# A recommendation network on one core: gathers without paced waits, and pair products in groups of four samples

## What was changed

GpSimd's program loses the function `pace` and the waits in it. The wait for the buffer (`after(pool, s_ft, ...)`) and that for the indices stay. In the products, a half in groups of four is 16 products of 128 weight columns (four samples padded to 32 features) with 108 columns that move; of the result only the four diagonal blocks are read. A half in pairs is 32 products of 59 weight columns with 54 that move. Before, the first half of each chunk went in fours, the second in pairs, and that of the last chunk sample by sample. Now all but the very last go in fours.

```diff
-        FIRST_PACED = 36
 ...
-            def fill_pace(g):
-
-                if g == 14:
-                    pool.wait_ge(s_wb, 6)
-                if g == 16:
-                    pool.wait_ge(s_h1, B1 // P)
-                if g == 18:
-                    pool.wait_ge(s_ft, LOTS)
-                if g == 20:
-                    pool.wait_ge(s_z, 1)
-                if g == 24:
-                    pool.wait_ge(s_ft, LOTS + 1)
 ...
-            def chunk_pace(c, i):
-
-                lots = HALVES * LOTS * (c + 1)
-                if c == 0 and i == 1:
-                    pool.wait_ge(s_ft, lots + 1)
-                if c > 0 and i == 0:
-                    pool.wait_ge(s_l[2], 2 * c - 1)
-                if c > 0 and i == 1:
-                    pool.wait_ge(s_l[2], 2 * c)
 ...
-                if i == 15:
-                    pool.wait_ge(s_z, 2 * c + 3)
 ...
             def gather_lot(c, h, j):
 
                 after(pool, s_ft, HALVES * LOTS * (c - 1) + LOTS * h + j + 1)
                 for g in range(LOT * j, LOT * j + lot_size(j)):
                     i = h * GATHERS + g
-                    pace(c * HALVES * GATHERS + i)
                     pool.indirect_dma_start(
 ...
-                (quads if h == 0 else sample_pairs if half < HALVES * CHUNKS - 1 else single_samples)(h)
+                quads(h) if half < HALVES * CHUNKS - 1 else single_samples(h)
 
             def quads(h):
 ...
-            def sample_pairs(h):
-
-                for g in range(GROUPS):
-                    for q in range(0, QUADS, 2):
-                        samples = featT[:, h, QUADS * g + q:QUADS * g + q + 2, :]
-                        at = g * GROUP_COLS + q * FEATS
-                        ins = nc.tensor.matmul(
-                            feat[QUAD * q:QUAD * q + PAIR_COLS, at:at + 2 * FEATS].rearrange("n (s m) -> n s m", s=2),
-                            samples.rearrange("d s n -> d (s n)")[:, 0:PAIR_COLS], samples[:, :, 0:FEATS],
-                            start=True, stop=True)
-                ins.then_inc(s_z, 1)
```

## What the kernel has to compute

```python
def mlp(x, Ws, bs):
    for W, b in zip(Ws, bs):
        x = relu(x @ W + b)
    return x

bot_out = mlp(dense_x, [bw0, bw1, bw2], [bb0, bb1, bb2])          # 13 -> 512 -> 256 -> 128
gathered = stack([emb[t][sparse_x[:, t]] for t in range(26)], 1)  # emb: 26 x 6250 x 128
features = concatenate([bot_out[:, None, :], gathered], 1)        # 512 x 27 x 128
Z = einsum('bnd,bmd->bnm', features, features)
x = concatenate([bot_out, Z[:, LI, LJ]], 1)                       # pairs i > j: 512 x 479
return mlp(x, [tw0, ..., tw4], [tb0, ..., tb4])                   # -> 1024 -> 1024 -> 512 -> 256 -> 1
```

## Where the time went without the edit

| | |
|---|---|
| time, median of 3 runs | 188.39 us (187.7 to 188.87) |
| the profiled execution | 187.7 us, its span 185.8 us |
| TensorE matmuls busy | 171.3 us (92%) |
| TensorE weight loads busy | 134.6 us (72%) |
| VectorE, ScalarE busy | 82.2 us (44%), 66.5 us (36%) |
| GpSimd busy | 100.4 us (54%), of which 104 gathers 99.2 us |
| granted TensorE clock | full |

### Profiler output for the unedited kernel

One profiled execution on the slowest core, in us unless ns is written; L12 is line 12 of the kernel. 1 busy time (PEld: TensorE's weight loads), 2 busy tenths in 40 slices (PEclk: granted clock), 3 DMA queues, 4 the chain that ended last, 5 costly groups with the idle time before them and its releaser, 6 DMA issues.

```text
span 185.8 us, 3059 instructions
## 1 busy us (share of the span) xinstructions
PE 171.3 (92%) x1226; PEld 134.6 (72%) x1226; DVE 82.2 (44%) x177; ACT 66.5 (36%) x103; POOL 100.4 (54%) x112
## 2 busy tenths in 40 slices
PE   0999999899599997998999999899999999999993
PEld 0435558658367696796878989787898897788892
DVE  3204495965155629463451246163405535411422
ACT  0567954674143538123132253112504423110201
POOL 4777773777777777876677577767772000000000
PEclk9999999999999999999999999999999999999999
DMA  3999961434499724343122143522222120000000
GB/s 95 332 365 386 385 211 28 102 66 76 96 301 355 288 53 96 69 91 72 40 45 56 42 91 69 109 51 52 49 58 69 23 41 17 4 0 0 0 0 4
DMA packets 10123, 19.91 MB, mean 107 GB/s; under 512 B 5639, under 2 KB 5771, under 8 KB 9981
## 3 DMA queue, kind: packets, MB, share of 16 engines
q1 hardware_dynamic: 6636, 12.89, 21.5%
q0 software_dynamic: 3328, 6.82, 16.3%
q10 hardware_dynamic: 144, 0.00, 0.0%
HBM read 18.26 MB, written 1.44 MB: 106 GB/s over the span
## 4 chain that ended last, share of the span: by engine, by line
PE 64%; POOL 14%; DMA 9%; issue 6%; DVE 2%; ACT 2%; SPq 2%; DVEq 0%; ACTq 0%; POOLq 0%
POOL rows L420 14%; PE acc L808 11%; PE acc L812 11%; PE acc L809 10%; PE feat L779 6%; PE turned L953 5%; PE feat L763 5%; DMA pairs<-pair_scratch 3%; PE turned L890 3%; DMA pair_scratch<-dots 2%; DMA rows<-in_emb,index 2%; PE feat L790 2%; PE acc L947 2%; PE feat L947 2%; DMA v<-in_bw 2%
## 5 line engine op out<-in xcount | busy, mean ns | idle before, releaser
L420 POOL DMA_INDIRECT rows<-in_emb,index x104 | 99.2, 954 | 40.7 <-issue 28.9
L808 PE MATMUL acc<-w1h,y_split 128*128 128x512 f32 x64 | 27.3, 427 | 0.0
L812 PE MATMUL acc<-w1h,y_split 128*128 128x512 f32 x64 | 25.6, 400 | 0.0
L809 PE MATMUL acc<-w1l,y_split 128*128 128x512 f32 x64 | 25.0, 391 | 0.0
L457 ACT ACTIVATE y_split<-turned 128x512 fp32r<-128x512 f32 x16 | 9.7, 607 | 34.7 <-PE turned L890 34.7
L444 ACT COPY featT<-feat 128x512 f32<-128x512 f32 x16 | 17.6, 1097 | 10.6 <-PE feat L763 10.5
L651 DVE SCALAR_TENSOR_TENSOR y_split<-turned,y_split 128x512 fp32r<-128x512 f32 x16 | 11.1, 691 | 18.7 <-ACT y_split L457 18.6
L808 PE MATMUL acc<-w2h,y_split 128*128 128x256 f32 x64 | 18.8, 294 | 0.0
L812 PE MATMUL acc<-w2h,y_split 128*128 128x256 f32 x64 | 18.0, 281 | 0.0
L809 PE MATMUL acc<-w2l,y_split 128*128 128x256 f32 x64 | 17.9, 279 | 0.0
L763 PE MATMUL feat<-ident,rows 128*128 128x128 f32 x104 | 15.2, 275 | 2.2 <-DMA rows<-in_emb,index 1.9
(11 more groups left out here) (109 smaller groups left out, 273.3 us busy)
## 6 DMA issues: line engine op xcount, KB each, us to landing
w1r<-in_w SPq DMA_DIRECT2D x8, 512.0 KB, 14.5
w2r<-in_w SPq DMA_DIRECT2D x4, 512.0 KB, 6.5
rows<-in_emb,index POOLq DMA_INDIRECT x104, 2.8
w0r<-in_w_pairs SPq DMA_DIRECT2D x3, 512.0 KB, 9.2
top<-in_top_rows SPq DMA_DIRECT2D x1, 1024.0 KB, 13.4
pair_scratch<-dots SPq DMA_DIRECT2D x8, 104.0 KB, 2.3
pair_scratch<-dots SPq DMA_DIRECT2D x8, 71.5 KB
v<-in_bw SPq DMA_DIRECT2D x1, 512.0 KB, 4.2
```

Source lines behind the costliest of these rows:

```text
L420: pool.indirect_dma_start(rows[:, i, :], None, table, bass.IndirectOffsetOnAxis(ap=index[:, c, i:i + 1], axis=0)).then_inc(s_gather[LOTS * ...
L808: nc.tensor.matmul(dst, ah, wh, start=first, stop=False)
L809: nc.tensor.matmul(dst, ah, wl, start=False, stop=False)
L812: return nc.tensor.matmul(dst, al, wh, start=False, stop=end)
```

## A guess before measuring

TensorE, busy for 92% of the span in fixed order, was taken as the bound: 4.9 us of longer products less 1.9 us of waits gives +3.0 on 188.39, so 191.4 us; predicted 191.3 us, range 189.7 to 192.6.

## On the chip

Run time went up by 2.4%.

| | before | changed |
|---|---|---|
| median | 188.34 us (12 executions) | 193.02 us (12 executions) |
| ratio, 95% interval | | 1.0241 (1.0192 to 1.0289) |
| the profiled execution | 187.7 us, span 185.8 | 192.64 us, span 190.7 |
| TensorE matmuls busy | 171.3 us | 177.6 us |
| mean granted clock | 1.0 | 0.99 |

The kernel became 4.7 us slower by the medians. Ratios here leave out the executions that ran over 1.5% above the quickest of their kernel; on the chip of the first four experiments that drops eight of thirteen of the kernel before, so there I read medians of all.

What follows compares the result with a forecast made beforehand.

Steps and rivals of the forecast that it cites:

- the products: TensorE's products over the full array: three halves go from pairs (1.87 us) to fours (3.49 us), adding 4.9 us, unhidden.
- The gathers: GpSimd without paced waits issues chunk 0 and 1 rows 2.2 us earlier; TensorE's two waits for rows, 1.9 us, go.
- its waits for xh, 3.5 us in three places, should stay as they are: TensorE's waits for the pairs' trip through memory: work filling that trip is unchanged, so the 3.5 us stay.
- The strongest counter-case: TensorE's waits for xh hang on work outside it, so longer products eat their 3.5 us: -0.5 us, time 187.9 us.

Runs made afterwards that it cites:

- the first four experiments: Kernel before without paced waits: 186.26 us; with only products in fours: 191.57; changed kernel with 20 fillers: 188.67; changed kernel, chunk 0's second half in pairs: 188.27.

## Looking back

### Why the prediction had the right cause and too small a loss

**The main cause, as forecast: the products.** The change turns three halves from products of two samples (59 weight columns) to products of four (128 weight columns). The forecast priced each at 3.49 against 1.87 us and all three at 4.9 us. The two timelines show 1.72, 1.67 and 1.62 us, together 5.0 us. This is what makes the changed kernel slower. With the products alone changed and every paced wait of GpSimd kept, the kernel took 191.57 us where the kernel before took 188.02 us on the same chip: 3.6 us of loss by the medians, and more by the ratio, 1.0304 (1.0136 to 1.0471), with four executions. In pairs, two products stand in different column groups of the array (columns 0 to 58 and 64 to 122), and 64 records start within 1.87 us, 29 ns apart; in fours they use all columns, and 32 records take 3.49 us, 109 ns apart. The Trainium skill, "TensorEngine Tiling (Array Packing)", section Key Properties, says that tiles of the array can load weights and multiply in parallel; the trace agrees: a product in pairs takes 58 ns for 54 columns that move, 1.1 ns each, and one in fours 218 ns for 108, 2.0 ns each. Work on 128 columns of which only the diagonal blocks are wanted is four times the useful result, against twice in pairs.

**The gathers: right in effect, but the saving is not theirs alone.** The forecast let TensorE's waits for gathered rows, 1.9 us, go because GpSimd is freed of a wait of 2.2 us. In the changed kernel they went. But they also went, down to 0.6 us, when only the products were changed: the long products of chunk 0 delay TensorE by 1.7 us, and the rows are there when it comes. So the saving can be had once, by either part. With the paced waits taken away alone the kernel took 186.26 against 188.02 us, and the ratio's interval (0.996 to 1.0053) doesn't prove a gain. In that kernel's profile the last gather of chunk 1 was issued 1.9 us earlier (68.34 instead of 70.28 us) and landed only 0.8 us earlier (73.78 instead of 74.61), since its transfer took 5.44 instead of 4.34 us, and TensorE waited 2.44 us for it. In another kernel without paced waits, which has the same program up to that point and only later halves in fours, the transfer took at most 4.0 us and there was no wait. The issue time alone doesn't set the arrival.

**The step that failed: "its waits for xh, 3.5 us in three places, should stay as they are", and with them the clock.** These are the waits for the high part of a chunk's dot products, which the first top layer needs. Their sum stayed, 3.5 us, but their lengths changed: the first, ahead of chunk 0's first layer, was 2.26 us instead of 1.88, and one of 1.03 us appeared in chunk 3, while those of chunks 1 and 2 shrank from 0.86 and 0.72 us to at most 0.18. Behind the first wait the granted clock fell to 0.50 (1.2 GHz) for some 3.4 us, with products 0.43 us apart instead of 0.23; from that layer's start to its first turned result it took 5.32 instead of 4.23 us. The forecast had no term for the clock at all, and this one costs 1.1 us of the 1.9 by which the profile of the changed kernel is later than the forecast's 3.0. The Trainium skill, "TensorE: Matmul & The Clock Gate", Part 1, says that the array's clock is gated between 1.2 and 2.4 GHz by how busy TensorE has been; the trace agrees, as the fall came behind 2.26 us of TensorE's own idle time. By that rule a wait can cost more than its length, and here 2.26 us of wait cost about 1.1 us more. Whether the change itself made the first wait longer is not shown: it was 2.66 us in a second profile of the changed kernel, and 2.24 and 1.98 us in two kernels without paced waits whose second half of chunk 0 was still in pairs.

**How much of the miss the clock explains: between 0.2 and 1.4 us, not settled.** Over 18 executions of the changed kernel the granted clock was 0.995 or more once; over 29 of the kernel before it was so 16 times. Within the kernel before, those 16 have a median of 186.6 us and the other 13 of 188.2 us, so an execution below 0.995 took about 1.6 us more there. The mean clocks of the two kernels are 0.987 and 0.995, and the difference of 0.0075 times a span of 189 us is 1.4 us, an estimate close to the 1.7 us that the forecast was short (191.3 against 193.02). What the change adds may be the long half ahead of the first wait: with chunk 0's second half in fours 1 of 22 executions was at 0.995 or more, with it in pairs 21 of 44; why isn't shown. With nine more filler matmuls (their result is not used) in that wait, which leave no wait there in the three profiles, the clock was 0.995 or more in all 22 executions of the two kernels. But side by side on one chip the filler gave the changed kernel 1.25 us (191.05 to 189.80) and the kernel before 1.1 us (187.07 to 185.98), so by the medians it took only 0.2 us off their difference. With the clock full in both kernels the change costs 3.8 us, against the forecast 3.0; the executions of the two kernels spread over 3.0 and 2.6 us, so the last 0.8 us are not explained. Medians of so few executions can be off by as much: the changed kernel with the filler lay 2.7 us above the kernel before on this chip and 0.7 us (188.67 against 188.02) on the other. The wait of 1.03 us in chunk 3 doesn't account for them: 0.7 us of it stood in two further profiles with every half but the last in fours, but none in the two of the changed kernel with the filler.

**The strongest counter-case did not come.** It was that the waits for xh would eat the longer products whole. Two of them did shrink, by about 1.4 us together, but the first grew by 0.4 us and the new one of 1.0 us came in, which took as much.

### What to carry to other kernels

Where an engine with a fixed order is the bound, price a changed step from neighbouring rows of both forms; that held here to 2% (5.0 against 4.9 us). Then ask of TensorE's waits whether one can grow, since it may pay a second time in clock (1.1 us behind a wait of 2.26 us here, nothing behind one of 1.88), and look at the granted clock of several executions, not of the profiled one alone: that of the kernel before showed 1.0, and nearly half of its executions were below 0.995. When two parts of a change can remove the same wait, count it once, and credit it to neither without a run of each alone.

### What the runs showed of the hardware that was not expected

- The fall to half clock came with a delay. After a wait of 2.26 us TensorE ran at full speed for over 1 us first (after one of 2.66 us for 0.7 us), and the slow stretch lasted some 3.4 us while the engine was fully busy. In the profiles, waits of 2.04, 2.26, 2.44 and 2.66 us had it behind them, those of 1.88 and 1.98 us had not, but nor had one of 2.24 us; the wait for the first weights, ahead of all matmuls, is not counted.
- A gather of 128 rows takes 2.8 us to land in the median, but the last of chunk 1 took 4.34 and 5.44 us in two profiles, with the DMA engines at 0.3 to 0.6 of their time.
- One indirect DMA on GpSimd took 2.15 us where 0.94 is usual, at 65.66 us in the changed kernel and at 64.36 us in its second profile; it delayed all later ones and nothing waited for it.
- The first weights that TensorE needs landed after 3.5 to 3.6 us in some executions and 4.6 to 4.8 us in others, with the same program. That moves the start of TensorE's work by up to 1.3 us, which is why differences under 1% needed many executions.
